# Features of batch 0 made during the last cross batch, and ScalarE making the diagonals, in a gated cross-attention and mixture-of-experts kernel

## The chip, the cores and the metric

The kernel runs on one core of one Trainium2 chip. The metric is the device time of one execution in microseconds (us); the median of the runs counts. TensorE is PE in the profile (its weight loads PEld), VectorE is DVE, ScalarE is ACT, GpSimd is POOL, and SyncE (SP) issues most of the DMAs.

## The reference, cut to what matters

Sixteen batches of x (100 rows of 512) attend to a context of 722 rows of 512. The change is in this first half. `Batt` weights the rows of x by a softmax over each row's largest similarity, so `hc_bar` is one row of 512 for each batch.

```python
Sim = (hc @ w1)[:, :, None] + (hq @ w2)[:, None, :] + einsum('bid,bjd->bij', hc * w3, hq) + b_sim[0]
hq_hat = einsum('bij,bjd->bid', softmax(Sim, axis=2), hq)
Batt = softmax(max(Sim, axis=2), axis=1)
hc_bar = einsum('bi,bid->bd', Batt, hc)[:, None, :]
feats = concatenate([hc, hq_hat, hc * hq_hat, hc * hc_bar], axis=-1)
x = x + tanh(g_xattn) * (feats @ W_qv + b_qv)
```

Here hc is the layer norm of x and hq the context. Behind it come a layer norm, an attention over 16 heads and a mixture of 8 experts with the two best for each row, which the change does not touch.

## The kernel before

The work runs in four stages, one behind the other: cross attention (to about 262 us), projection of the features (to about 422), attention with routing (to about 700), experts (to the end). Each engine has its own program, written out by hand, and engines meet in semaphores; there is no planner. `over_batches` gives batches 0 and 1, then a loop over pairs, then the last two. A product of fp32 precision is made of three matmuls on operands split into a high part (rounded to fp32r) and a low part (the rest).

The cross stage handles one batch at a time. TensorE (`cross`) makes the similarities, transposes the context of the next batch, and sums hq in six chunks (L1028). In the last batch three small steps of the softmax over rows, `pool_step`, stand between those chunks; VectorE and ScalarE do the parts between them and end with `pool_w`, the weights Batt of all batches. The hq rows, normalised on ScalarE (L801), are transposed back on TensorE (L983) and copied to `fT` by `hq_features` (L761). `fT` keeps, for each batch, hc and hq with the features on the partitions.

The projection multiplies 12 chunks of features (4 of hc, 4 of hq, 4 of their product) with W. The fourth part of W, which belongs to hc * hc_bar, is not given own features: hc_bar scales its rows, and it is added to the first part: We = W_hc + hc_bar * W_bar. So each batch has a We of its own, 4 chunks of 128x512. The steps of batch b, with the engine that does each:

- diagonal (VectorE, `diag_of`, L1362): ident scaled by column b of `pool_w`. A matmul with ones (TensorE, `weights_of`, L1040, the "eb" matmul) spreads the weights over the partitions.
- mean row (VectorE, `mean_row`, L1368, L1371): hc times the weights, then a sum, which gives `hcb`.
- scaling (ScalarE, `scale_w`, L820): We = W_bar times `hcb`, four chunks. It waits for all four Wel of the batch before.
- addition (GpSimd, `effective_w`, L706): We += W_hc, four chunks, each with both inputs in SBUF.
- Weh (ScalarE, L839) and Wel (VectorE, L1425): high and low part, four each. Weh waits for `y_done` of the batch before, since it has one buffer.
- features: product (VectorE, `product`, L1377), high parts (ScalarE, `round_first`, L812, and `round_second`, L825), low parts (VectorE, `low_features`, L1383, L1386), in two buffers.
- products (TensorE, `project`, L1060 to L1062): 24 matmuls on W's own parts, then 12 on Weh and Wel, into one of two PSUM banks. `weights_of(b + 1)` runs ahead of them.
- residual (VectorE, `residual`, L1410, L1412, L1416): bias, gate, sum into x, statistics.

ScalarE's order in batch b of the projection is: four Weh of b, the two high parts of b + 1, the four scalings of b + 1. VectorE's order is: product and mean row of b + 1, four Wel of b, low parts of b + 1, diagonal of b + 2, residual of b - 1. In the last but one batch VectorE has no diagonal to make and adds eight aggregates and one short instruction (`row_stats`, L1258 and L1260).

## Time and profile before

| what | value |
|---|---|
| median of 3 runs | 1206.15 us (1201.63 to 1206.44) |
| profiled execution, its own time | 1205.7 us |
| its span, first to last instruction | 1204.0 us |
| mean granted TensorE clock | 0.969 of 2.4 GHz |
| busy: TensorE, VectorE, ScalarE, GpSimd | 1096.7, 855.0, 580.1, 263.2 us |

The span starts at 0, and all times below are counted from it. A row of the timeline gives the start, the length, the engine, the line and the instructions that it merges; what stands in brackets is how long the engine had stood idle and which instruction released it. A length runs from the start of the first merged instruction to the end of the last, with any wait for a shared resource inside.

### The profile page before, as it was taken

What the parts mean: (1) busy time and instruction counts of PE and PEld (TensorE: products, weight loads), DVE (VectorE), ACT (ScalarE), POOL (GpSimd) and SP (SyncE); (2) the same over time, 40 slices, a digit from 0 to 9 for tenths busy, and PEclk for the clock granted to TensorE, in tenths of its full rate; (3) what the DMA queues carried; (4) which work ended last, traced back from release to release, by engine and by line L of the source; (5) the groups of instructions that cost most, each with busy time, mean ns of one, the idle gap of its engine ahead of it and who ended that gap; (6) DMA issues with size and microseconds to landing.
All of it is one profiled execution on the core that took longest, in us unless ns stands there. A gap on an engine that the chain in (4) does not pass through costs nothing.

```text
span 1204.0 us, 21177 instructions
## 1 busy us (share of the span) xinstructions
PE 1096.7 (91%) x6788; PEld 901.0 (75%) x6788; DVE 855.0 (71%) x2006; ACT 580.1 (48%) x1292; POOL 263.2 (22%) x221
## 2 busy tenths in 40 slices
PE   3999999969999989999999829999999999999993
PEld 3666666636666668887877629989989999998992
DVE  3765555538999966766666558878888887888881
ACT  1344444445666534444444325645555564565560
POOL 1032000015666701222222221111111111111111
PEclk8999999988999999999999959999999999999997
DMA  7343333449990000110003277688688778878754
GB/s 211 103 134 134 98 98 98 149 59 355 380 356 0 0 12 15 29 27 27 19 22 99 75 224 250 208 252 250 209 257 240 235 220 243 252 208 263 234 135 126
DMA packets 124080, 189.77 MB, mean 158 GB/s; under 512 B 35032, under 2 KB 36284, under 8 KB 123976
## 3 DMA queue, kind: packets, MB, share of 16 engines
q1 hardware_dynamic: 113134, 169.27, 42.1%
q0 software_dynamic: 10496, 19.18, 8.5%
q10 hardware_dynamic: 410, 0.82, 0.2%
q8 instruction: 21, 0.34, 0.1%
q14 instruction: 19, 0.16, 0.0%
HBM read 137.02 MB, written 55.49 MB: 160 GB/s over the span
## 4 chain that ended last, share of the span: by engine, by line
PE 67%; DVE 12%; ACT 6%; DMA 5%; issue 5%; SPq 2%; POOL 1%; DVEq 1%; ACTq 0%; POOLq 0%
PE bank L1028 7%; PE bank L1221 6%; PE bank L1223 6%; PE bank L1222 6%; PE bank L1237 6%; PE bank L1239 6%; PE bank L1238 6%; DMA ctx<-in_ctx_dram 5%; PE bank L1113 4%; DVE Wel L1425 3%; PE bank L1187 3%; PE bank L1081 2%; PE bank L1090 2%; PE bank L1129 2%; ACT att L860 2%
## 5 line engine op out<-in xcount | busy, mean ns | idle before, releaser
L1221 PE MATMUL bank<-mTh,w1l 128*128 128x256 f32 x640 | 182.3, 285 | 4.7 <-DVE w1l L1624 4.7
L1223 PE MATMUL bank<-mTh,w1h 128*128 128x256 f32 x640 | 182.2, 285 | 0.0
L1222 PE MATMUL bank<-mTl,w1h 128*128 128x256 f32 x640 | 182.2, 285 | 0.0
L733 POOL DMA_INDIRECT total<-y_t,row_i x40 | 66.3, 1658 | 419.9 <-DVE y_t L1651 390.5
L930 ACT ACTIVATE w2h<-raw 128x512 fp32r<-128x512 f32 x160 | 99.7, 623 | 109.8 <-PE bank L1239 108.1
L706 POOL TENSOR_TENSOR We<-We,W_hc 128x512 f32<-128x512 f32 x64 | 100.1, 1596 | 214.4 <-ACT We L820 214.4
L1221 PEld LDWEIGHTS bank<-mTh,w1l 128*128 128x128 f32 x640 | 124.0, 194 | 5.8 <-issue 5.1
L1237 PE MATMUL bank<-w2h,h1l 128*128 128x512 f32 x320 | 126.4, 395 | 0.0
L1239 PE MATMUL bank<-w2h,h1h 128*128 128x512 f32 x320 | 124.7, 390 | 0.0
L1222 PEld LDWEIGHTS bank<-mTl,w1h 128*128 128x128 f32 x640 | 124.0, 194 | 0.7
L1238 PE MATMUL bank<-w2l,h1h 128*128 128x512 f32 x320 | 124.5, 389 | 0.0
L1223 PEld LDWEIGHTS bank<-mTh,w1h 128*128 128x128 f32 x640 | 123.9, 194 | 0.0
L933 ACT ACTIVATE h1f<-bank,b_t 128x256 f32<-128x256 f32 x160 | 75.8, 474 | 78.6 <-PE bank L1223 78.6
L1661 DVE TENSOR_TENSOR w2l<-raw,w2h 128x512 fp32r<-128x512 f32 x160 | 109.6, 685 | 1.1 <-ACT w2h L930 0.9
L1624 DVE TENSOR_TENSOR w1l<-raw,w1h 128x512 fp32r<-128x512 f32 x160 | 99.6, 685 | 0.0
L1028 PE MATMUL bank<-ctx,probT 128*100 128x512 f32 x192 | 88.5, 609 | 7.5 <-ACT probT L788 7.5
L860 ACT ACTIVATE att<-bank,nsmax 100x100 f32<-100x100 f32 x256 | 63.5, 361 | 58.0 <-DVE nsmax L1461 57.7
L911 ACT ACTIVATE w1h<-raw 128x512 fp32r<-128x512 f32 x160 | 85.4, 629 | 0.0
L1301 DVE TENSOR_TENSOR ctxTl<-bank,ctxTh 128x512 fp32r<-128x512 f32 x96 | 58.6, 650 | 28.6 <-ACT ctxTh L746 28.4
L719 POOL DMA_INDIRECT lists<-mla,x_row_i x32 | 33.9, 1061 | 198.2 <-DVE x_row_i L1566 193.3
L976 PE MATMUL bank<-ident,ctx 128*128 128x128 f32 (+1 forms) x384 | 50.3, 276 | 26.0 <-DMA ctx<-in_ctx_dram 25.4
L1666 DVE TENSOR_TENSOR h1l<-h1f,h1h 128x256 fp32r<-128x256 f32 x160 | 68.1, 426 | 5.5
(206 smaller groups left out, 2334.8 us busy)
## 6 DMA issues: line engine op xcount, KB each, us to landing
raw<-in_L_ffn_w_dram SPq DMA_DIRECT2D x40, 1024.0 KB, 8.1
raw<-in_L_ffn_w_dram SPq DMA_DIRECT2D x20, 2048.0 KB, 9.1
lists<-zeros SPq DMA_DIRECT2D x12, 2560.0 KB, 21.3
ctx<-in_ctx_dram SPq DMA_DIRECT2D x16, 768.0 KB
xs<-lists SPq DMA_DIRECT2D x20, 512.0 KB, 8.0
ctx<-in_ctx_dram SPq DMA_DIRECT2D x16, 512.0 KB
b_t<-in_L_ffn_b_dram SPq DMA_DIRECT2D x20, 256.0 KB, 8.1
total<-x_all SPq DMA_DIRECT2D x1, 3200.0 KB
```

What stands on the lines that cost most here:

```text
L706: pool.tensor_tensor(We[:, c, :], We[:, c, :], W_hc[:, c, :], ALU.add).then_inc(We_done, 1)
L860: ins = act.activation(att[u][:, h, :], bank[2 * u + h // 4][0:S, (h % 4) * S:(h % 4 + 1) * S], ACT.Exp, bias=nsmax[u][:, h:h + 1])
L930: act.activation(w2h[:, f, :], raw2[:, f, :], ACT.Copy).then_inc(w2h_done, 1)
L1028: t = nc.tensor.matmul(bank[5][0:S, :], probT[0:r, j, :], ctx[p][0:r, j, :], start=(j == 0), stop=(j == JC - 1))
L1221: nc.tensor.matmul(bank[f % 2][:, 0:TR], wl, mTh[p][:, c, :], start=(c == 0), stop=False)
L1222: nc.tensor.matmul(bank[f % 2][:, 0:TR], wh, mTl[p][:, c, :], start=False, stop=False)
L1223: m = nc.tensor.matmul(bank[f % 2][:, 0:TR], wh, mTh[p][:, c, :], start=False, stop=(c == KC - 1))
L1237: nc.tensor.matmul(bank[4 + w][:, :], hl, w2h[:, f, :], start=(f == 0), stop=False)
L1238: nc.tensor.matmul(bank[4 + w][:, :], hh, w2l[:, f, :], start=False, stop=False)
L1239: m = nc.tensor.matmul(bank[4 + w][:, :], hh, w2h[:, f, :], start=False, stop=(f == FC - 1))
L1624: dve.tensor_tensor(w1l[:, part[0], part[1]], raw1[:, i, :], w1h[:, part[0], part[1]].bitcast(F32), ALU.subtract).then_inc(w1l_done, 1)
L1661: dve.tensor_tensor(w2l[:, f, :], raw2[:, f, :], w2h[:, f, :].bitcast(F32), ALU.subtract) \
```

## The change

ScalarE makes the diagonals (`weighted_ident`), with the same scale in a copy of the identity. The features of batch 0 (product, high parts, low parts) are made between the steps of the last cross batch, on the engines that made them before. On TensorE the order at the handover is new: ones matmul of batch 0, the products of 4 chunks of batch 0, the transposes of batch 15, ones matmul of batch 1, the other products. The wait for the split W moves ahead of all this. On ScalarE the scaling of batch 0 comes before the hq features of batch 15, and diagonal b + 2 is made after the scalings of b + 1. Weh, b_qv_b and y_b lie elsewhere in SBUF. `round_first`, `scale_w`, `round_second`, `product` and `low_features` stay as they are and are only defined earlier; they are cut here.

```diff
@@ -220,14 +220,16 @@
         cursor[0] = region_b
         wqk = place("wqk", [P, KC, 2 * LAT])
         wv = place("wv", [P, KC, LAT])
+        Weh = place("Weh", [P, KC, D], F32R)
+        b_qv_b = place("b_qv_b", [S, D])
+        y_b = place("y_b", [S, D])
+        assert cursor[0] <= region_b + 2 * JC * D * 4
+        cursor[0] = region_b + 2 * JC * D * 4
         fh = [place(f"fh{i}", [P, NF, S], F32R) for i in range(2)]
         fl = [place(f"fl{i}", [P, NF, S], F32R) for i in range(2)]
         prod = place("prod", [P, KC, S])
         We = place("We", [P, KC, D])
-        Weh = place("Weh", [P, KC, D], F32R)
         Wel = place("Wel", [P, KC, D], F32R)
-        b_qv_b = place("b_qv_b", [S, D])
-        y_b = place("y_b", [S, D])
         end = max(end, cursor[0])
 
         cursor[0] = region_s
@@ -761,6 +763,34 @@
+            def round_first(nb, q):
...
+            def weighted_ident(nb):
+
+                act.wait_ge(pool_d, 1)
+                act.wait_ge(eb_done, nb)
+                act.activation(diag[:, :], ident[0:S, 0:S], ACT.Copy, scale=pool_w[:, bass.ds(nb, 1)]) \
+                    .then_inc(diag_done, 1)
+
             def cross(b, p):
                 last = isinstance(b, int) and b == B - 1
                 if not (isinstance(b, int) and b == 0):
@@ -791,9 +821,11 @@
                     high_ctxT(b + 1, (4, 5))
                     high_aT(b + 1)
                 else:
-
+                    round_first(0, 0)
+                    round_second(0, 0)
                     act.wait_ge(pool_c, 1)
                     act.activation(pool_e[:, :], pool_e[:, :], ACT.Exp).then_inc(pool_exp, 1)
+                    weighted_ident(0)
                 apart(act, pool_const)
                 act.wait_ge(inv_done, b + 1)
                 act.wait_ge(probT_ps, 2 * b + 2)
@@ -801,34 +833,11 @@
                 act.activation(hqn[:, 0:D], bank[5][0:S, :], ACT.Copy, scale=prob_inv[:, 0:1]).then_inc(hqn_sb, 1)
 
             over_batches(act, cross)
-            hq_features(B - 1)
-
-            def round_first(nb, q):
...
-            act.wait_ge(pool_d, 1)
+
             act.wait_ge(W_hc_loaded, 32)
             scale_w(0, 0)
-            round_first(0, 0)
-            round_second(0, 0)
+            hq_features(B - 1)
+            weighted_ident(1)
 
             def project(b, p):
@@ -841,6 +850,8 @@
                     round_first(b + 1, 1 - p)
                     round_second(b + 1, 1 - p)
                     scale_w(b + 1, 1 - p)
+                if not (isinstance(b, int) and b >= B - 2):
+                    weighted_ident(b + 2)
 
             over_batches(act, project)
@@ -1032,25 +1043,14 @@
                 t.then_inc(hq_ps, 1)
 
             over_batches(pe, cross)
-            hq_transposes(B - 1)
 
             def weights_of(nb):
 
                 pe.wait_ge(diag_done, nb + 1)
                 nc.tensor.matmul(bank[2][:, 0:S], ones[0:S, :], diag[:, :], start=True, stop=True).then_inc(eb_done, 1)
 
-            weights_of(0)
-
-            def project(b, p):
-                pe.wait_ge(w_split, 2 * NS)
-                pe.wait_ge(fh_highhalf, b + 1)
-                pe.wait_ge(fl_highhalf, b + 1)
-
-                if not (isinstance(b, int) and b < 2):
-                    pe.wait_ge(y_biased, b - 1)
-                if not (isinstance(b, int) and b == B - 1):
-                    weights_of(b + 1)
-                for k in (*range(KC, NF), *range(KC)):
+            def products(b, p, chunks):
+                for k in chunks:
                     if k >= KC:
                         wh, wl = Wh[:, k - KC, :], Wl[:, k - KC, :]
                     else:
@@ -1060,7 +1060,27 @@
                     nc.tensor.matmul(bank[p][0:S, :], fl[p][:, k, :], wh, start=(k == KC), stop=False)
                     nc.tensor.matmul(bank[p][0:S, :], fh[p][:, k, :], wl, start=False, stop=False)
                     t = nc.tensor.matmul(bank[p][0:S, :], fh[p][:, k, :], wh, start=False, stop=(k == KC - 1))
-                t.then_inc(y_done, 1)
+                if chunks[-1] == KC - 1:
+                    t.then_inc(y_done, 1)
+
+            pe.wait_ge(w_split, 2 * NS)
+            weights_of(0)
+
+            def project(b, p):
+                pe.wait_ge(fh_highhalf, b + 1)
+                pe.wait_ge(fl_highhalf, b + 1)
+
+                if not (isinstance(b, int) and b < 2):
+                    pe.wait_ge(y_biased, b - 1)
+                if isinstance(b, int) and b == 0:
+                    products(b, p, range(KC, 2 * KC))
+                    hq_transposes(B - 1)
+                    weights_of(1)
+                    products(b, p, (*range(2 * KC, NF), *range(KC)))
+                else:
+                    if not (isinstance(b, int) and b == B - 1):
+                        weights_of(b + 1)
+                    products(b, p, (*range(KC, NF), *range(KC)))
 
             over_batches(pe, project)
@@ -1345,31 +1365,6 @@
...
-
-            def diag_of(nb):
-                dve.wait_ge(eb_done, nb)
-                dve.tensor_scalar(diag[:, :], ident[0:S, 0:S], pool_w[:, bass.ds(nb, 1)], None, ALU.mult) \
-                    .then_inc(diag_done, 1)
...
@@ -1386,12 +1381,29 @@
                 dve.tensor_tensor(fl[q][:, 2 * KC:NF, :], prod[:, :, :], fh[q][:, 2 * KC:NF, :].bitcast(F32),
                                   ALU.subtract).then_inc(fl_highhalf, 1)
 
-            diag_of(0)
+            own(dve.tensor_tensor(rmax[:, :], rowsim_all[:, :], nmax_all[:, :], ALU.subtract))
+            dve.tensor_scalar(rmax[:, :], rmax[:, :], b_sim_b[0:S, :], None, ALU.add).then_inc(pool_a, 1)
+            dve.wait_ge(hq_sb, 1)
+            product(0)
+            dve.wait_ge(pool_ps, 1)
+            own(dve.tensor_reduce(pool_max[:, :], bank[0][0:B, 0:S], axis=AX.X, op=ALU.max))
+            dve.tensor_copy(pool_maxb[:, :], pool_max[:, :].to_broadcast([B, S])).then_inc(pool_b, 1)
+            low_features(0, 0)
+            dve.wait_ge(pool_ps, 2)
+            dve.tensor_tensor(pool_e[:, :], rmax[:, :], bank[0][0:S, 0:B], ALU.subtract).then_inc(pool_c, 1)
+            dve.wait_ge(pool_ps, 3)
+            own(dve.reciprocal(pool_w[:, :], bank[0][0:S, 0:B]))
+            dve.tensor_tensor(pool_w[:, :], pool_w[:, :], pool_e[:, :], ALU.mult).then_inc(pool_d, 1)
+            def mean_row(nb, q):
+
+                dve.wait_ge(eb_done, nb + 1)
+                dve.tensor_tensor(scaled[:, :, :], fT[:, nb, 0:KC, :], bank[2][:, 0:S].rearrange("p (o s) -> p o s", o=1)
+                                  .to_broadcast([P, KC, S]), ALU.mult).then_inc(scaled_done, 1)
+                dve.wait_ge(scaled_done, nb + 1)
+                dve.tensor_reduce(hcb[q][:, :], scaled[:, :, :], axis=AX.X, op=ALU.add).then_inc(hcb_done, 1)
+
             mean_row(0, 0)
             dve.wait_ge(hq_sb, B)
-            product(0)
-            diag_of(1)
-            low_features(0, 0)
             dve.wait_ge(bqv_loaded, 16)
             dve.wait_ge(gate_done, 1)
@@ -1426,8 +1438,6 @@
                         .then_inc(Wel_done, 1)
                 if not (isinstance(b, int) and b == B - 1):
                     low_features(b + 1, 1 - p)
-                if not (isinstance(b, int) and b >= B - 2):
-                    diag_of(b + 2)
                 if not (isinstance(b, int) and b == 0):
                     residual(b - 1, 1 - p)
                 if isinstance(b, int) and b == B - 2:
```

## Rows read from the trace of the kernel before

**Rows 1.** The page: its span, and busy us, share and instructions of each engine.
```profile
span 1204.0 us, 21177 instructions
...
PE 1096.7 (91%) x6788; PEld 901.0 (75%) x6788; DVE 855.0 (71%) x2006; ACT 580.1 (48%) x1292; POOL 263.2 (22%) x221
```

**Rows 2.** Busy by stage: us, busy us and (x instructions) of PE, PEld, DVE, ACT, POOL; granted clock; DMA.
```profile
250.00:283.00 33.00, 21.13 (x75) 12.63 (x74) 15.35 (x27) 13.40 (x26) 10.47 (x8) 0.74 0.56 150
...
283.00:430.00 147.00, 137.44 (x612) 97.34 (x611) 135.52 (x215) 90.44 (x145) 92.90 (x59) 0.99 0.55 200
```

**Rows 3.** Timeline of a steady projection batch, and the last scaling: start, length, engine, line.
```profile
297.78 2.57 ACT L820 ACTIVATE We<-W_bar,hcb 128x512 f32<-128x512 f32 x4 [0.54 <-DVE Wel L1425]
...
298.58 6.24 POOL L706 TENSOR_TENSOR We<-We,W_hc 128x512 f32<-128x512 f32 x4 [3.21 <-ACT We L820]
...
299.05 1.30 DVE L1362 TENSOR_SCALAR diag<-ident,pool_w 100x100 f32<-100x100 f32 x1
...
302.92 0.75 DVE L1377 TENSOR_TENSOR prod<-fT 128x400 f32 x1
...
304.67 2.51 DVE L1425 TENSOR_TENSOR Wel<-We,Weh 128x512 fp32r<-128x512 f32 x4
...
304.86 0.63 ACT L839 ACTIVATE Weh<-We 128x512 fp32r<-128x512 f32 x1 [0.96 <-POOL We L706]
...
307.22 2.57 ACT L820 ACTIVATE We<-W_bar,hcb 128x512 f32<-128x512 f32 x4 [0.53 <-DVE Wel L1425]
...
410.98 2.57 ACT L820 ACTIVATE We<-W_bar,hcb 128x512 f32<-128x512 f32 x4 [0.59 <-DVE Wel L1425]
```

**Rows 4.** Timeline of TensorE: the eb matmuls of two batches.
```profile
284.32 0.36 PE L1040 MATMUL bank<-diag,ones 100*128 100x100 f32 x2
...
292.83 0.36 PE L1040 MATMUL bank<-diag,ones 100*128 100x100 f32 x2
```

**Rows 5.** By source line: three additions of batch 0, and all diagonals (ns min/median/max).
```profile
L706 POOL TENSOR_TENSOR We<-We,W_hc x3: 1266/1271/1276, 266.6 to 269.0; 128x512 f32<-128x512 f32 x3
...
L1362 DVE TENSOR_SCALAR diag<-ident,pool_w x16: 268/1307/1311, 262.4 to 402.8; 100x100 f32<-100x100 f32 x16
```

**Rows 6.** Timeline of the handover from the cross stage to the projection.
```profile
254.76 0.26 ACT L788 ACTIVATE probT<-pair 82x100 f32<-82x100 f32 x1
...
261.67 1.08 PE L1028 MATMUL bank<-ctx,probT 82*100 82x512 f32 x2
...
262.36 0.27 DVE L1362 TENSOR_SCALAR diag<-ident,pool_w 100x100 f32<-100x100 f32 x1
...
264.02 0.39 PE L1040 MATMUL bank<-diag,ones 100*128 100x100 f32 x2
...
265.54 0.57 DVE L1377 TENSOR_TENSOR prod<-fT 128x400 f32<-128x400 f32 x1
...
265.74 2.56 ACT L820 ACTIVATE We<-W_bar,hcb 128x512 f32<-128x512 f32 x4 [1.01 <-DVE hcb L1371]
...
271.09 1.63 DVE L1386 TENSOR_TENSOR fl<-prod,fh 128x400 fp32r<-128x400 f32 x1
...
272.98 0.72 PE L1040 MATMUL bank<-diag,ones 100*128 100x100 f32 x2 [8.57 <-DVE fl L1386]
```

**Rows 7.** Busy by stretches of 2 us before the handover (columns as in rows 2).
```profile
252.00:254.00 2.00, 0.34 (x4) 0.34 (x5) 0.90 (x4) 1.40 (x3) 0.00 (x0) 1.00 0.03 0
...
254.00:256.00 2.00, 1.32 (x6) 0.60 (x5) 0.15 (x1) 0.84 (x4) 0.00 (x0) 0.77 0.03 0
```

**Rows 8.** Timeline of the last projection batch.
```profile
415.35 1.06 DVE L1260 TENSOR_SCALAR var_eps<-mv 100x8 f32<-100x8 f32 x1
...
416.33 1.88 DVE L1425 TENSOR_TENSOR Wel<-We,Weh 128x512 fp32r<-128x512 f32 x3
...
419.40 0.63 ACT L839 ACTIVATE Weh<-We 128x512 fp32r<-128x512 f32 x1 [2.34 <-POOL We L706]
```

**Rows 9.** By source line: the third and fourth addition of the last batch (ns min/median/max).
```profile
L706 POOL TENSOR_TENSOR We<-We,W_hc x2: 1299/2158/3017, 415.1 to 416.3; 128x512 f32<-128x512 f32 x2
```

More of the change, by code:

```diff
@@ L762, in hq_features, with scale_w, round_second @@
                                ACT.Copy).then_inc(hq_sb, 1)
+            def round_first(nb, q):
+                if not (isinstance(nb, int) and nb < 2):
+                    act.wait_ge(y_done, nb - 1)
+                apart(act, pool_const)
+                act.wait_ge(hq_sb, nb + 1)
+                act.activation(fh[q][:, 0:2 * KC, :], fT[:, nb, :, :], ACT.Copy).then_inc(fh_lowhalf, 1)
+            def scale_w(nb, q):
+                act.wait_ge(hcb_done, nb + 1)
+                if not (isinstance(nb, int) and nb == 0):
+                    act.wait_ge(Wel_done, KC * nb)
+                for c in range(KC):
+                    act.activation(We[:, c, :], W_bar[:, c, :], ACT.Copy, scale=hcb[q][:, c:c + 1]) \
+                        .then_inc(W_scaled, 1)
+            def round_second(nb, q):
+                act.wait_ge(prod_done, nb + 1)
+                act.activation(fh[q][:, 2 * KC:NF, :], prod[:, :, :], ACT.Copy).then_inc(fh_highhalf, 1)
+            def weighted_ident(nb):
[3 more added lines that the diff above has]
+                    .then_inc(diag_done, 1)
             def cross(b, p):
@@ L803, in _ @@
             over_batches(act, cross)
-            hq_features(B - 1)
-            def round_first(nb, q):
-                if not (isinstance(nb, int) and nb < 2):
-                    act.wait_ge(y_done, nb - 1)
-                apart(act, pool_const)
-                act.wait_ge(hq_sb, nb + 1)
-                act.activation(fh[q][:, 0:2 * KC, :], fT[:, nb, :, :], ACT.Copy).then_inc(fh_lowhalf, 1)
-            def scale_w(nb, q):
-                act.wait_ge(hcb_done, nb + 1)
-                if not (isinstance(nb, int) and nb == 0):
-                    act.wait_ge(Wel_done, KC * nb)
-                for c in range(KC):
-                    act.activation(We[:, c, :], W_bar[:, c, :], ACT.Copy, scale=hcb[q][:, c:c + 1]) \
-                        .then_inc(W_scaled, 1)
-            def round_second(nb, q):
-                act.wait_ge(prod_done, nb + 1)
-                act.activation(fh[q][:, 2 * KC:NF, :], prod[:, :, :], ACT.Copy).then_inc(fh_highhalf, 1)
-            act.wait_ge(pool_d, 1)
             act.wait_ge(W_hc_loaded, 32)
             scale_w(0, 0)
-            round_first(0, 0)
-            round_second(0, 0)
+            hq_features(B - 1)
+            weighted_ident(1)
             def project(b, p):
```

17 lines of the change are left out of this document (removed).

## The prediction

> **What bounds the kernel now.** I read the page first: TensorE is 91% busy in a span of 1204.0 us [rows 1]. The change touches only the end of the cross stage and the projection, so I then asked for busy times by stage. In the handover (250 to 283 us) TensorE is busy 21.1 of 33 us at a mean granted clock of 0.74; in the projection (283 to 430) it is busy 137.4 of 147 and VectorE 135.5 [rows 2]. Both can give something, so I read the timeline of one steady batch.
>
> There ScalarE's We scaling starts at 297.78 and 307.22, and for the last batch at 410.98 [rows 3], so a batch takes (410.98 - 297.78) / 12 = 9.43 us. I call this a round. TensorE alone needs less: 292.83 - 284.32 = 8.51 us lie between the eb matmuls of two batches without a stall, 0.23 per product with 36 of them [rows 4]. The round is a loop over three engines: scaling starts; 0.80 us later GpSimd's four additions (6.24); 0.04 later the fourth rounding of Weh (304.86); then ScalarE's two feature roundings, after which it is free at 307.22 - 0.53 = 306.69; then it waits 0.53 us for VectorE's fourth Wel [rows 3]. The reader is to see that VectorE begins the four Wel only at 304.67, when the additions are nearly over, because its queue is full. That looks like the thing to relieve.
>
> The next view spoils this. A GpSimd addition takes 1.27 us when VectorE leaves it alone, and VectorE's diagonal takes 0.268 us at its shortest but 1.307 at the median [rows 5]. In the round the additions take 6.24 instead of 4 x 1.27 = 5.08, and the diagonal, issued at 299.05, ends at 300.35, about when the first addition does [rows 3]. So additions exclude the diagonal, and also VectorE's instructions with two SBUF inputs (Wel, low parts, product, residual), as the last round will show. I call what they take in turns the pair. 1.04 us of the diagonal is waiting for it; it holds the pair itself for no more than 0.27.
>
> **The change, part by part.** *Allocation:* Weh, b_qv_b and y_b move to where ctx1 lay, and the features to where the split context lay, free once the last similarity is done. No time by itself.
>
> *Features of batch 0 in the last cross batch.* ScalarE is done with its last probT copy at 255.02 [rows 6], and both it and VectorE then mostly wait for TensorE's hq products until 262.75. The product (0.57), the two high roundings (1.83 less the Weh's 0.63, so 1.2) and the two low parts fit there [rows 3, 6]. Cost: nothing; without that cover about 3 us.
>
> *ScalarE makes the diagonal.* It never showed this form. Nearest rows: a copy of 82x100 at 0.26 us; above it a scaled copy of 512 columns, 2.57 / 4 = 0.64; below it nothing is free, so 0.15. I take 0.25, the same width [rows 3, 6]. For batch 0 it starts at 262.4 as VectorE's does, so the ones matmul can run at 262.85, behind the last hq product (261.67 + 1.08), instead of 264.02: 1.17 us earlier. The first scaling then starts at 265.74 - 1.17 = 264.6 [rows 6].
>
> *Order on TensorE.* Today it idles 8.57 us until the low features, and goes on at 272.98 [rows 6]. Now 12 products start at 263.2 and take 2.8 us at the full clock; then come the transposes of batch 15; then it waits for diagonal 1, which is queued on ScalarE behind the four scalings (264.6 + 2.5 = 267.1) and the copy of the hq features (0.5): 267.9. TensorE stands from 266.3 to 267.9. The other 24 products (5.7) and 12 on Weh and Wel (2.8) end project(0) at 276.5 instead of 284.3 [rows 4]. A fall of the clock in that gap would add up to 2 us: it fell at 254 to 256, after TensorE had mostly stood from 252 [rows 7].
>
> What counts is when rounds start. Additions of batch 0 run from 265.4; the product holds them up by about 0.45 and three Wel by 1.75 (below), so they end at 265.4 + 5.0 + 2.2 = 272.5, and the second scaling starts 1.8 later, at 274.2. Batch 1 has no residual in its round, which would hold the pair about as long as a Wel (1.88 / 3 = 0.6), so it takes 9.8 and the third scaling starts at 284.0.
>
> *The round R after it.* Here I had to choose. Taking 1.3 us from VectorE brings its four Wel forward by as much, to 303.4: then the third addition is just ending and the fourth is next. The trace has such a case in the last batch, for which there is no diagonal today. A short instruction waits for the pair at 415.35; three Wel start at 416.33 and take 1.88 together, each at its normal pace; and the fourth addition, issued at 416.3, takes 3.017, so 1.75 late [rows 8, 9]. Only then can the fourth Weh (419.40) and the fourth Wel follow. VectorE comes earlier and pushes the addition on which everything waits behind three Wel. The sum: 0.80 to the first addition; additions 6.24 + 1.75, less 0.2, because ScalarE no longer waits for Wel before it scales, so that the first addition meets less of the low part: 7.8; 0.04; and 306.69 - 304.86 = 1.83 until ScalarE is free. R = 0.80 + 7.8 + 0.04 + 1.83 = 10.5; the last batch's own numbers (419.40 - 410.98 = 8.42, + 1.83 = 10.25, with no product in the way [rows 3, 8]) put it nearer 10.3. I take 10.4, against 9.43. TensorE's 8.5 and ScalarE's work (about 6.6 with the diagonal) are below that. Diagonal b+2 is ready 2.8 us after a scaling start, and TensorE stands some 1.9 us per round for it.
>
> The Trainium skill has a rule on this: "SBUF — State Buffer", section "Who interferes with whom", says that a VectorE instruction with two SBUF inputs and a GpSimd instruction that reads SBUF block each other for the whole instruction, and that issue order decides who waits. The diagonal's 1.3 us agree. Read strictly, it speaks for rival A, since the addition is issued before the second Wel.
>
> Does the first Wel come ahead of the fourth addition? Today it is issued 0.15 us before an addition ends (304.67 against 298.58 + 6.24 = 304.82), 1.75 behind the product, which itself had to wait for an addition's end [rows 3]. The same distance would hold one addition earlier. So I say yes.
>
> *Sum.* The last scaling starts at 284.0 + 13 x 10.4 = 419.2, against 410.98: +8.2 us, the handover's gain inside (third start today: 297.78 - 9.4 = 288.4). What follows the last scaling is as today. The profiled execution took 1205.7 us for its span of 1204.0; 1205.7 + 8.2 = 1213.9. The median of the runs is 0.45 above it, so 1214.
>
> **Rivals.** Within 0.5% (about what a measurement of this kernel can tell from no change) is 1200.1 to 1212.2.
>
> A. *GpSimd slips in between two Wel.* For it: in the handover the second low part, issued right behind the first, took 1.63 us [rows 6], because an addition went between them. The hold of three Wel is against it. If it happens after the first Wel, the fourth addition comes 1.2 us sooner: R = 9.1 to 9.4. Second scaling at 273, third at 282.4, last at 282.4 + 13 x 9.3 = 403.3: -7.7, so 1198.5 (1196 to 1200). This is the faster side, and it decides below R = 9.45.
>
> B. *The loop stays about as long* (R 9.4 to 9.7: the addition gets in after the second Wel, or the engines settle in today's order) and only the handover pays: third scaling at 283.5, last at 405.7 to 409.6: 1201 to 1205.
>
> C. *VectorE's relief is paid in full*, as the busy shares alone would say. Then ScalarE's chain bounds, R = 9.43 - 0.53 = 8.9, third at 282.0, last at 397.7: -13, so 1193. The pair speaks against it: four Wel (2.5) and the additions (5.08) fill 7.6 us, and low parts, product and residual want it too.
>
> D. *The clock.* With 1.9 us of standing per round TensorE might fall to 0.50, the 1.2 GHz level. Its 8.5 us would become some 16 and the round with it, up to 70 us in all. A gap of about that length preceded the fall in rows 7; a single fall would be absorbed by the standing time.
>
> **How the numbers follow.** Forecast 0.50, A 0.22, B 0.15, C 0.10, D 0.03. In the forecast R from 10.2 to 10.6 gives 1211.4 to 1216.6, its own range; a fifth of its chance lies below 1212.2. Slower: 0.40 of it and D less a little of the edge, 0.41. Faster: 0.18 of A, C 0.10 and an edge of B, 0.30. Same: the rest, 0.29. The range, 1195 to 1217, leaves out C, D and the outer edges.
>
> **What would show it.** Right: scaling starts 10.2 to 10.6 apart; the fourth addition of each round at about 3.0 us; ScalarE's fourth Weh waiting for GpSimd over 2 us; VectorE idle before its fourth Wel; first products near 263.2 at clock 1.0, and project(0) over near 276.5; the diagonal at 0.2 to 0.3 on ScalarE. Wrong: additions all below 1.8 us (A or C); TensorE's batches 8.5 to 8.9 apart (C); a granted clock of the projection below 0.9 (D). If the diagonal costs 0.64 on ScalarE, TensorE starts 0.4 later in each round, which its standing time still covers.

## The result, and the profile after

The changed kernel takes 1200.53 us in the median of 8 runs (1196.67 to 1202.08), the kernel before 1207.03 in 8 runs beside it. The ratio is 0.9948, with a 95% interval from 0.993 to 0.9965: faster, by about the 0.5% that can be told from no change. Set beside other kernels it gave 0.9935 [0.9916, 0.9955] in another six runs. The forecast was 1214, slower. The profiled execution took 1199.11 us.

The page of the changed kernel (span; busy us, share and instructions of each engine; the chain that ended last). They answer to [rows 1].
```profile
span 1197.4 us, 21178 instructions
...
PE 1098.1 (92%) x6788; PEld 901.1 (75%) x6788; DVE 854.1 (71%) x1990; ACT 583.5 (49%) x1308; POOL 269.4 (22%) x221
...
PE 67%; issue 8%; POOL 6%; ACT 6%; DMA 6%; DVE 3%; SPq 2%; ACTq 0%; POOLq 0%; DVEq 0%
PE bank L1039 7%; PE bank L1241 6%; PE bank L1242 6%; PE bank L1243 6%; POOL We L708 6%; PE bank L1257 6%; PE bank L1259 6%; PE bank L1258 6%; PE bank L1133 5%; DMA ctx<-in_ctx_dram 5%; PE bank L1207 3%; PE bank L1110 2%; PE bank L1149 2%; PE bank L1101 2%; ACT att L871 2%
```
The chain now holds GpSimd's additions (POOL We L708, 6%): POOL has 6% of it and DVE 3%, where the page of before has POOL 1% and DVE 12%. The stages of [rows 2], after the change (us; busy us of PE, PEld, DVE, ACT, POOL; granted clock):
```profile
250.00:283.00 33.00, 26.93 (x108) 16.02 (x107) 21.52 (x34) 20.42 (x40) 13.69 (x10) 0.95 0.57 149
283.00:430.00 147.00, 136.48 (x599) 95.80 (x598) 134.72 (x204) 90.38 (x166) 95.81 (x57) 0.98 0.55 200
```
TensorE works 26.9 of the 33 us of the handover instead of 21.1, at a granted clock of 0.95 (full level, 2.4 GHz) instead of 0.74. The handover's timeline, which answers to [rows 6]:
```profile
253.24 0.26 ACT L818 ACTIVATE probT<-pair 82x100 f32<-82x100 f32 x1
253.37 0.88 ACT L772 ACTIVATE fh<-fT 128x800 fp32r<-128x800 f32 x1
...
255.71 0.97 DVE L1378 TENSOR_TENSOR fl<-fT,fh 128x800 fp32r<-128x800 f32 x1
...
260.17 1.08 PE L1039 MATMUL bank<-ctx,probT 82*100 82x512 f32 x2
...
261.38 0.44 PE L1050 MATMUL bank<-diag,ones 100*128 100x100 f32 x2
...
263.13 2.56 ACT L780 ACTIVATE We<-W_bar,hcb 128x512 f32<-128x512 f32 x4 [1.07 <-DVE hcb L1403]
...
266.40 0.47 PE L1050 MATMUL bank<-diag,ones 100*128 100x100 f32 x2 [1.47 <-ACT diag L791]
```
The features of batch 0 are ready at 257, in time in which both engines waited before, and TensorE's first products follow the last hq product at once. The last hq product ends at 260.17 + 1.08 = 261.25 (262.75 before), and it is the point from which I count, because the cross stage ends at 259.0 in one profile and at 262.75 in another. The third scaling starts at 280.48, 19.23 behind it (before: 288.39 - 262.75 = 25.64), the last one at 401.31, 140.06 behind it (before: 410.98 - 262.75 = 148.23). So 6.4 us come from the handover and 1.8 from the 13 rounds behind it: (401.31 - 280.48) / 13 = 9.29 a round, against 9.43.

Part of the 6.4 us is the clock. In the kernel before TensorE stood for 8.57 us [rows 6], and the granted clock was 0.50 (the 1.2 GHz level) from 266 to 278 us. Before, two stretches of 2 us (columns as in [rows 2]) and ScalarE's first Weh of batch 1; then the handover of the changed kernel:
```profile
266.00:268.00 2.00, 0.00 (x0) 0.00 (x0) 0.29 (x2) 2.00 (x4) 1.40 (x2) 0.50 0.89 170
276.00:278.00 2.00, 2.00 (x6) 1.37 (x5) 2.00 (x4) 0.59 (x1) 0.00 (x0) 0.50 1.03 372
284.52 2.19 ACT L839 ACTIVATE Weh<-We 128x512 fp32r<-128x512 f32 x4 [4.54 <-PE bank L1062]
...
263.00:283.00 20.00, 16.50 (x74) 11.35 (x73) 16.11 (x21) 15.66 (x28) 13.69 (x10) 1.00 0.91 237
```
Before, the first 12 products behind the pause followed each other at 0.43 us instead of 0.23, so batch 0 was done about 12 x 0.2 = 2.4 us later, and the Weh of batch 1 waited 4.54 us for it, on the way to the third scaling. My estimate from these rows is that some 2 of the 6.4 us are the clock's and the rest is order; no run has the one without the other.

A steady round after the change (answers to [rows 3]):
```profile
299.06 2.57 ACT L780 ACTIVATE We<-W_bar,hcb 128x512 f32<-128x512 f32 x4
299.87 6.63 POOL L708 TENSOR_TENSOR We<-We,W_hc 128x512 f32<-128x512 f32 x4 [2.65 <-ACT We L780]
301.11 0.95 DVE L1424 SCALAR_TENSOR_TENSOR x_all<-y_b,tg,x_all 100x512 f32 x1
301.54 0.36 ACT L791 ACTIVATE diag<-ident,pool_w 100x100 f32<-100x100 f32 x1
302.28 0.69 DVE L1428 BATCH_NORM_STATS2 stats<-x_all  x1 [0.22 <-DVE x_all L1424]
302.90 0.75 DVE L1372 TENSOR_TENSOR prod<-fT 128x400 f32 x1
303.57 0.56 DVE L1400 TENSOR_TENSOR scaled<-fT,bank 128x400 f32<-128x400 f32 x1
304.16 0.57 DVE L1403 TENSOR_REDUCE hcb<-scaled 128x4 f32<-128x400 f32 x1
304.65 3.61 DVE L1437 TENSOR_TENSOR Wel<-We,Weh 128x512 fp32r<-128x512 f32 x4
306.54 0.63 ACT L848 ACTIVATE Weh<-We 128x512 fp32r<-128x512 f32 x1 [1.07 <-POOL We L708]
307.07 0.86 ACT L772 ACTIVATE fh<-fT 128x800 fp32r x1
307.84 0.52 ACT L785 ACTIVATE fh<-prod 128x400 fp32r<-128x400 f32 x1
308.29 0.73 ACT L780 ACTIVATE We<-W_bar,hcb 128x512 f32<-128x512 f32 x1
```
Here ScalarE scales right behind its feature roundings, without the 0.53 us for the fourth Wel. But the additions now take 6.63 instead of 6.24, and the four Wel 3.61 us instead of about 2.5. Where those 1.1 us are shows the timeline of single instructions, VectorE's first two Wel and GpSimd's fourth addition:
```profile
304.65 0.71 DVE L1437 TENSOR_TENSOR Wel<-We,Weh 128x512 fp32r<-128x512 f32 x1
304.77 1.74 POOL L708 TENSOR_TENSOR We<-We,W_hc 128x512 f32<-128x512 f32 x1
305.28 1.78 DVE L1437 TENSOR_TENSOR Wel<-We,Weh 128x512 fp32r<-128x512 f32 x1
```
The fourth addition gets in behind the *first* Wel, and the second one waits for it. In the last batch it does not; there the changed kernel does what the kernel before did [rows 8, 9]:
```profile
406.67 1.88 DVE L1437 TENSOR_TENSOR Wel<-We,Weh 128x512 fp32r<-128x512 f32 x3
406.68 3.02 POOL L708 TENSOR_TENSOR We<-We,W_hc 128x512 f32<-128x512 f32 x1
409.73 0.63 ACT L848 ACTIVATE Weh<-We 128x512 fp32r<-128x512 f32 x1 [2.34 <-POOL We L708]
```
Right behind the last scaling all is as before: the first hsT copy comes 13.07 us later (414.38), before 13.06. From the last scaling's start to the end of the span the fourteen profiles of this case lie between 793.0 (the kernel before, the shortest) and 800.2 us. That goes in part with the granted clock where the attention ends and the experts begin: from 260 to 330 us behind the last scaling it is 0.76 on average in the kernel before and in e4 (793.0 and 793.8 us) and 0.71 in the changed kernel and in e1 (796.1 and 796.8). So single spans are worth 3 us either way; the stages below are compared by their timelines and the kernels by their ratios.

### The profile page after: what moved, and what is told of

It is laid out like the page before. It is cut to its first block, busy times and chain, and to the rows that moved or that the text cites. A ratio compares the mean times of both kernels' runs of the same rounds, so it can differ in the third digit from the quotient of the medians.

```text
span 1197.4 us, 21178 instructions
## 1 busy us (share of the span) xinstructions
PE 1098.1 (92%) x6788; PEld 901.1 (75%) x6788; DVE 854.1 (71%) x1990; ACT 583.5 (49%) x1308; POOL 269.4 (22%) x221
## 4 chain that ended last, share of the span: by engine, by line
PE 67%; issue 8%; POOL 6%; ACT 6%; DMA 6%; DVE 3%; SPq 2%; ACTq 0%; POOLq 0%; DVEq 0%
PE bank L1039 7%; PE bank L1241 6%; PE bank L1242 6%; PE bank L1243 6%; POOL We L708 6%; PE bank L1257 6%; PE bank L1259 6%; PE bank L1258 6%; PE bank L1133 5%; DMA ctx<-in_ctx_dram 5%; PE bank L1207 3%; PE bank L1110 2%; PE bank L1149 2%; PE bank L1101 2%; ACT att L871 2%
## 5 line engine op out<-in xcount | busy, mean ns | idle before, releaser
L708 POOL TENSOR_TENSOR We<-We,W_hc 128x512 f32<-128x512 f32 x64 | 106.2, 1690 | 200.3 <-ACT We L780 200.3
```

What stands on the lines that cost most here:

```text
L708: pool.tensor_tensor(We[:, c, :], We[:, c, :], W_hc[:, c, :], ALU.add).then_inc(We_done, 1)
```

## The experiments

**The two halves alone.** e1_handover has the new order and allocation but leaves the diagonals on VectorE; e2_diagonal is the kernel before with ScalarE's diagonals.
```
e1  -  act: weighted_ident(nb) and its calls
    +  dve: def diag_of(nb) ...; diag_of(0); diag_of(1); diag_of(b + 2) behind low_features
e2  the reverse, in the kernel before
```


> The new handover alone: VectorE makes the diagonals again. Theory 1 (the gain is the earlier start of the rounds): scaling starts stay 9.4 us apart as before, the third scaling starts some 6 us earlier than before when counted from the last probT copy, and the time is 5 to 6 us below before, 1201 to 1202. Theory 2 (the gain comes from VectorE's relief in each round): under 2 us below before. The last two diagonals each wait for the pair, so the third scaling may lose up to 1 us against the whole change.

> ScalarE's diagonals alone, with the handover of before. Theory 1: rounds of 9.3 instead of 9.43, 13 of them, so 1.5 to 2 us below before, which can't be told from none. Theory 2: rounds near 8.9, 5 to 7 us below. What the prediction on record would say: rounds of 10.4, over 10 us above before.

Measured: e1 0.997 [0.9956, 0.9983], e2 0.9997 [0.9983, 1.001]. From the last hq product to the last scaling e1 takes 141.77 (-6.5 us) with rounds of 9.41 to 9.44; e2 146.33 (-1.9) with rounds of 9.23 and 9.36 in turn. Their sum is -8.4, and the whole change has -8.2. The handover's gain is that of the new order, with TensorE's early start, and the diagonal's is that of 0.14 us per round; neither needs the other. Moving the diagonal never made a round of 10.4, in either order of the handover.

The kernel times show less than the stage does. By its ratio e1 is 3.6 us faster (2.0 to 5.3), not the 5 to 6 that were expected or the 6.5 of the stage, and the whole change 6.3 us here and 7.8 in the other six runs, against 8.2. The stretch behind the last scaling takes it back in part (793.0 us before, 796.8 in e1, 796.1 after); whether the edits lengthen that stretch is open.

**Additions that read next to nothing.** e3_no_reads leaves out most of the addition of W_hc: it adds 8 of 512 columns and then clears a tile that nobody reads.
```
- pool.tensor_tensor(We[:, c, :], We[:, c, :], W_hc[:, c, :], ALU.add).then_inc(We_done, 1)
+ (pool.wait_ge: GpSimd waits for its own step before)
+ pool.tensor_tensor(We[:, c, 0:8], We[:, c, 0:8], W_hc[:, c, 0:8], ALU.add)
+ pool.memset(scratch[:, :], 0.0).then_inc(We_done, 1)
```


> The changed kernel with GpSimd's additions replaced by a sum over 8 columns and a memset of 960, about as long as one addition (1.2 us), so that GpSimd keeps its time but reads almost nothing: the sum W_hc + hc_bar * W_bar is left out for the other columns. Theory 1 (GpSimd's reads and VectorE's instructions with two SBUF inputs exclude each other, and the round is the sum of both): every Wel at 0.68 us, rounds at TensorE's own 8.5 to 8.6, so 13 x 0.7 = 9 us below the changed kernel. Rival (the chain scaling, addition, rounding bounds by its own length): GpSimd's four still take 5 us or more in a row, and the round stays above 9.

Measured: 0.986 [0.984, 0.9879]; rounds of 8.47 and 8.59, TensorE's own length. VectorE in it:
```profile
300.07 2.49 DVE L1441 TENSOR_TENSOR Wel<-We,Weh 128x512 fp32r<-128x512 f32 x4
...
303.95 0.90 POOL L712 MEMSET scratch<- 128x960 f32 x1
304.72 0.75 DVE L1428 SCALAR_TENSOR_TENSOR x_all<-y_b,tg,x_all 100x512 f32 x1 [0.17 <-DVE y_b L1426]
...
307.51 0.57 DVE L1404 TENSOR_TENSOR scaled<-fT,bank 128x400 f32<-128x400 f32 x1 [0.66 <-PE bank L1054]
```
GpSimd still takes some 5.5 us for its four steps (303.40 to 308.94), no less than four undisturbed additions (4 x 1.27 = 5.1 [rows 5]), yet VectorE waits for no engine but TensorE, 0.66 us per round. So VectorE's row of instructions takes 8.52 - 0.66 = 7.86 us by itself, and I take all above that in the other kernels as time in which an addition has the pair. GpSimd's steps are also 1.1 us shorter here than in the changed kernel (5.5 for 6.63), so e3 relieves both chains, that of VectorE and that of ScalarE and GpSimd.

**Another instruction ahead of the Wel.** e4_short_ts puts an 8-column instruction ahead of the four Wel. It takes 0.17 to 0.18 us in every steady round, beside additions too, so it doesn't wait for the pair.
```
+ dve.tensor_scalar(scratch[:, :], ones[:, 0:8], 1.0, None, ALU.mult)
  for c in range(KC): (the four Wel)
```


> The changed kernel with one short instruction of VectorE (a tensor_scalar over 8 columns) ahead of the four Wel in each batch, as the row statistics stood there in the last batch. Theory 1 (it is this short instruction that lets three Wel run in one block before the fourth addition, which misled the prediction): the fourth addition at about 3.0 us, rounds of 10.3, 12 us or more above the changed kernel. Rival (the last batch is special in another way): the addition still gets in after the first Wel, rounds of 9.3 to 9.4, within 2 us of the changed kernel.

Measured: 0.9962 [0.9947, 0.9977]; rounds 9.31 to 9.46, mean 9.38. In one round all four Wel follow the additions (305.82, 2.48 us together) while the product is the one caught (1.46 us), and this round is 9.46. In the other twelve the fourth addition gets in behind the first Wel, as in the changed kernel. In the last batch the block of three stayed. Who goes first moves the round by 0.1 us, not by 1. A steady round of e4, and its last batch:
```profile
314.07 0.68 DVE L1439 TENSOR_TENSOR Wel<-We,Weh 128x512 fp32r<-128x512 f32 x1
314.09 1.81 POOL L709 TENSOR_TENSOR We<-We,W_hc 128x512 f32<-128x512 f32 x1
314.67 1.78 DVE L1439 TENSOR_TENSOR Wel<-We,Weh 128x512 fp32r<-128x512 f32 x1
...
406.45 1.07 DVE L1281 TENSOR_SCALAR var_eps<-mv 100x8 f32<-100x8 f32 x1
407.45 3.10 POOL L709 TENSOR_TENSOR We<-We,W_hc 128x512 f32<-128x512 f32 x1
407.51 1.88 DVE L1439 TENSOR_TENSOR Wel<-We,Weh 128x512 fp32r<-128x512 f32 x3
```

**What makes the block of three in the last batch.** Ahead of it stand the row statistics of the first eight batches; e5_stats_late moves them behind the four Wel. a1_after is the changed kernel again, beside it.
```
- if b == B - 2: (wait; row_stats(0, B // 2))       behind residual(b - 1)
+ if b == B - 1: (wait; row_stats(0, B // 2))       behind the four Wel
```


> The changed kernel again, on the chip and beside the runs of the three kernels that follow, so that they can be set against it. Every theory expects what was measured: about 0.5% below the kernel before, rounds of 9.2 to 9.4 us, and in the last batch the first three low parts in a block with a fourth addition of 3.0 us.

> Only the last batch is touched: the row statistics of the first eight batches (8 aggregates and the 100x8 tensor_scalar of 1.06 us) go behind the four low parts of the last batch instead of ahead of them. The first low part then starts about 0.9 us earlier, while the third addition runs, not at the moment at which the fourth one starts. If the block of three low parts there comes of that coincidence (0.01 us between the two starts), the fourth addition falls from 3.02 to about 1.7, the fourth rounding comes 1.3 us earlier, and hsT with it, 0.5 to 1.3 us earlier relative to the last scaling. Rival (a last batch is always in that order, since nothing of a next batch stands around it): the block stays, three low parts at 0.6 us each and a fourth addition of 3.0. Against the kernel before: about 0.995 either way, the difference is to be seen in the profile.

Measured: 0.9935 [0.9916, 0.9955] and 0.9942 [0.9922, 0.9962], no difference. The last batch of e5, single instructions (Wel, third and fourth addition):
```profile
405.00 0.99 DVE L1437 TENSOR_TENSOR Wel<-We,Weh 128x512 fp32r<-128x512 f32 x1
405.40 1.74 POOL L708 TENSOR_TENSOR We<-We,W_hc 128x512 f32<-128x512 f32 x1
...
407.10 1.75 POOL L708 TENSOR_TENSOR We<-We,W_hc 128x512 f32<-128x512 f32 x1
```
The block is gone, the four additions take 6.76 instead of 7.58, and it is worth nothing, since the row statistics now stand ahead of the residual (first hsT 13.00 us behind the last scaling). So the block did hang on what stands ahead of the first Wel. In the last batch the first Wel and the fourth addition are issued 0.01 to 0.02 us apart (416.33 and 416.35 before, 406.67 and 406.68 after); in a steady round the first Wel is 0.12 ahead. That coincidence is not enough: in twelve steady rounds of e4 they are as close (314.07 and 314.09), and the addition gets in behind the first Wel; in its last batch the addition is even issued first, and three Wel go ahead of it. What the nine profiles with the block share is the short instruction of the row statistics ahead of the Wel, which had itself waited for the third addition: it takes 1.06 to 1.08 us in eight of them and 0.47 in e7. In e5, k1, k2 and e8, which have no such block, it takes 0.17. That this wait makes the block is not tested by itself.

**Which engine's chain is the round.** By now two readings stood: ScalarE's and GpSimd's chain (2.65 us and the four additions), or VectorE's row (7.86 and its waits). k1_fused and k2_fused take additions away and give VectorE one or two instructions instead:
```
+ dve.scalar_tensor_tensor(We[:, c, :], W_bar[:, c, :], hcb[q][:, c:c + 1], W_hc[:, c, :], ALU.mult, ALU.add)
- for c in range(KC):    (ScalarE's scalings, GpSimd's additions)
+ for c in range(3):     (k2: range(2))
```


> One of the four chunks of We is made by one VectorE scalar_tensor_tensor (W_bar times the column of hcb plus W_hc), right behind the four low parts; ScalarE scales three chunks, GpSimd adds three. Theory (the pair of shared reads is full all through a round, so a round is the sum of what holds it): 3 additions of about 1.14 instead of 4, and one more VectorE hold of about 0.75 beside today's 4.77, so 3.42 + 4.77 + 0.75 = 8.94, against 9.29; over 14 rounds 5 us less. Rival 1 (GpSimd's chain of four additions and the rounding behind it is what sets the round, whoever holds the pair): three additions of 1.66 take 1.6 us away, so the round falls to TensorE's own 8.52 and the gain is 10 us. Rival 2 (VectorE's instructions in a row set the round): one more instruction there makes the round 0.7 us longer, 10.0, and the kernel 10 us slower than the changed one.

> As the kernel above, but with two chunks by VectorE and two by GpSimd. Theory (sum of the holds): 2 x 1.14 + 4.77 + 1.50 = 8.55, as long as TensorE's own 8.52; but VectorE's own instructions then add up to about 7.8 + 1.5 = 9.3 us with what little they wait, so I expect the round between 8.6 and 9.3 and VectorE rather than the pair as what sets it. Rival 1 (GpSimd's chain alone): 8.52. Rival 2 (VectorE's row alone): 10.7.

Measured: k1 1.0017 [1.0001, 1.0032] with rounds of 10.03; k2 1.019 [1.0171, 1.0209] with rounds of 11.49. The sum of all holds fails: with one addition less GpSimd is free for 4.8 us in a round, and it doesn't help, for VectorE has no gap above 0.22 us. For k1 the rival with VectorE's row foretold 10.0; k2 is above even that (10.7), because two of its low-part instructions are now caught by an addition. In k1 one is; all of its low parts by source line (ns min/median/max):
```profile
L1393 DVE TENSOR_TENSOR fl<-prod,fh x16: 556/1670/1679, 257.6 to 412.3; 128x400 fp32r<-128x400 f32 x16
```

**Relief and load for VectorE.** e6_sum_act moves the sum over the samples to ScalarE, e7_two_stats does bn_stats twice; neither touches the pair.
```
e6  - dve.tensor_reduce(hcb[q], scaled, axis=AX.X, op=ALU.add)          (batches 1 to 15)
    (on ScalarE, between its third and fourth Weh:)
    + act.activation(scaled[:, c, :], scaled[:, c, :], ACT.Copy, accum_out=hcb[q][:, c:c + 1])   x4
e7  + dve.bn_stats(scratch[:, :], x_all[:, b, :])
```


> The changed kernel with one more piece of VectorE's row gone to ScalarE: from batch 1 on the sum over the 100 samples (tensor_reduce to hcb, 0.57 us, no second SBUF input, so no hold of the pair) is made by four 128x100 activations with accum_out between ScalarE's third and fourth rounding of We, where it waits 1.07 us for GpSimd. Theory, formed anew after the fused chunks (VectorE's row of instructions, the time that they wait for an addition included, is the round): 9.29 - 0.50 = 8.8, and if no addition gets in at one more place, over 14 rounds 6 to 7 us less than the changed kernel, about 0.989 of the kernel before. Rival (the pair of shared reads is full and its sum is the round): nothing is taken from the pair, the round stays at 9.2 to 9.3 and the ratio at 0.994. Second rival: ScalarE becomes late (four activations of about 0.25 to 0.3 us are longer than its wait of 1.07), the fourth rounding and the scaling come 0.1 us later, and the round is at most 9.4.

> The changed kernel with bn_stats of each batch of this stage done twice (the first result goes to an unused tile). That adds 0.62 us to VectorE's row and no hold of the pair. Theory (VectorE's row is the round): 9.29 + 0.62 = 9.9, 14 rounds 8.7 us more than the changed kernel, about 1.001 of the kernel before. Rival (the pair is full): the round stays at 9.3 and the ratio at 0.994, since what is added can lie beside an addition.

Measured: e6 0.9946 [0.9926, 0.9965] with rounds of 9.29, e7 0.9978 [0.9961, 0.9995] with rounds of 9.56. My theory of VectorE's row alone is wrong in both: relief of 0.57 gives nothing, load of 0.62 costs 0.27. In the changed kernel 2.65 + 6.63 = 9.28 us is the round too, so the chain of ScalarE and GpSimd has no slack either. In e6, the four Wel and the additions:
```profile
298.61 6.64 POOL L708 TENSOR_TENSOR We<-We,W_hc 128x512 f32<-128x512 f32 x4 [2.65 <-ACT We L780]
...
302.30 0.56 DVE L1411 TENSOR_TENSOR scaled<-fT,bank 128x400 f32<-128x400 f32 x1
302.79 4.22 DVE L1449 TENSOR_TENSOR Wel<-We,Weh 128x512 fp32r<-128x512 f32 x4
```
VectorE comes to its Wel 0.5 us sooner and waits that much longer in them (4.22 instead of 3.61).

**Relief for ScalarE.** The chain of ScalarE and GpSimd was left. e8_early_round moves both feature roundings into ScalarE's waits and lets each chunk be scaled by itself; k5_first_early moves only the first.
```
  for c in range(KC):                                   (ScalarE, project)
+     if c == 2: round_first(b + 1, 1 - p)              (k5: if c == 3)
+     if c == 3: round_second(b + 1, 1 - p)             (k5: stays behind the loop)
      act.wait_ge(We_done, KC * b + c + 1); (Weh)
+ in scale_w (e8 only): act.wait_ge(Wel_done, KC * (nb - 1) + c + 1) for each c
```


> The changed kernel with ScalarE's two feature roundings of the next batch (0.86 and 0.52 us) ahead of the third and of the fourth rounding of We, where ScalarE waits 0.95 and 1.07 us for GpSimd, and the scaling of a chunk waits only for the low part of that chunk. In the changed kernel a round is 2.65 us (first scaling to first addition 0.81, then the fourth rounding and the two feature roundings) and four additions (6.65). Theory A (this chain of ScalarE and GpSimd is the round, as the sum moved to ScalarE and the doubled bn_stats left it): 1.3 us of the 2.65 go, the chain is 8.0, TensorE's own 8.52 takes over, and the kernel is 10 us below the changed one, about 0.986 of the kernel before. Theory B (the pair of shared reads is full: additions of 1.14, the low parts, products and residual add up to about 9.3): GpSimd starts earlier and its additions wait longer, the round stays at 9.2 to 9.3 and the ratio at 0.994.

> The changed kernel with only ScalarE's first feature rounding (0.86 us) ahead of the fourth rounding of We, in the 1.07 us in which ScalarE waits there for GpSimd; the second one and the scaling, with its one wait for all four low parts, stay where they are. Reckoning by the chain of ScalarE and GpSimd: the second rounding ends 0.52 us behind the fourth rounding of We, the fourth low part 0.61 us behind it, so the scaling starts about 0.5 us earlier and the round is 8.8, the kernel 6 to 7 us below the changed one (0.989 of the kernel before). Reckoning by VectorE's row, which is without a gap in every kernel so far (7.85 us of its own work, and 1.1 us for each of its instructions that an addition gets ahead of: one in the changed kernel, three where both roundings were moved): an earlier first addition meets the low features instead of free time of the pair, a second instruction is held, and the round is 9.3 with at most one held and up to 10.4 with two. I take 9.3 to 9.6 as likelier than 8.8.

Measured: e8 1.0167 [1.0141, 1.0193] with rounds of 11.22; k5 0.9954 [0.9935, 0.9973] with rounds of 9.29 and scalings that now wait 0.7 us for the fourth Wel. Neither theory for e8 foretold a slower kernel. For k5 I had taken 9.3 to 9.6 as likelier than 8.8, and it came. VectorE in e8 has three instructions caught by an addition in each round, and no gap above 0.22 us:
```profile
301.82 3.59 DVE L1440 TENSOR_TENSOR Wel<-We,Weh 128x512 fp32r<-128x512 f32 x4
305.33 2.08 DVE L1381 TENSOR_TENSOR fl<-fT,fh 128x800 fp32r<-128x800 f32 x1
307.34 1.67 DVE L1384 TENSOR_TENSOR fl<-prod,fh 128x400 fp32r<-128x400 f32 x1
```
The scalings there come in two groups (three, then one), since each waits for its own Wel, and the four additions run from 303.40 to 310.14: over the Wel and over both low parts. e8 changes two things at once, the place of both roundings and what each scaling waits for; which of them costs the 1.9 us is not separated.

**All of them together.** VectorE's own work in a round is 7.86, plus or minus what the edit adds or takes; its waiting is the round less that. Beside it stands the same waiting read another way, from how much longer than undisturbed its instructions are (median or mean of a line, less 0.68 for a Wel, 0.98 and 0.56 for the low parts, 0.27 for the diagonal).
```
kernel   own work            round   waiting   whose instructions are long, us
before   7.86 + 0.2 = 8.1     9.43    1.4      diagonal 1.0
after    7.86                 9.29    1.4      second Wel 1.1
e3       7.86                 8.52    0        none; waits 0.66 for TensorE
e6       7.86 - 0.5 = 7.4     9.29    1.9      Wel 1.7
e7       7.86 + 0.6 = 8.5     9.56    1.1      Wel 1.0
e4       7.86 + 0.1 = 8.0     9.38    1.4      a Wel, once the product, 1.0
k1       7.86 + 0.7 = 8.5    10.03    1.5      low part 1.1
k2       7.86 + 1.35 = 9.2   11.49    2.3      two low parts 2.2
e8       7.86                11.22    3.4      Wel 1.1, two low parts 2.2
```
One instruction caught from its start by an addition costs VectorE about 1.1 us; in e6 the first Wel also meets the end of one (1.31 us instead of 0.68), which makes the 1.7. The 0.3 to 0.4 us that are left over in most rows lie in the product and the residual (0.76 and 0.95 us after, 0.56 and 0.75 in e3). The change has as many caught instructions in a round as before, one: the diagonal was the caught one, now the second Wel is. Both columns come from the same profile: the table says where VectorE's time goes, and does not foretell how many instructions an edit will have caught.

## Why the prediction was wrong

**The step that failed** is the term of R that I took from the last batch, that VectorE "comes earlier and pushes the addition on which everything waits behind three Wel": additions of 6.24 + 1.75 - 0.2 = 7.8 us and R = 10.4. The additions took 6.65 and R is 9.29. The premise of that step was right: VectorE does come earlier, and the first Wel is issued ahead of the fourth addition, by 0.12 us (I said 0.15). What doesn't follow is that the second and third go ahead of it too. One example, in a batch with row statistics ahead of it, stood for thirteen without them; e5 shows that the example itself goes away when those statistics do. The short instruction that waits for the pair at 415.35, which I named and passed over, is one thing that sets that batch apart from the steady rounds. The diagonal's own time [rows 5] and the second low part at 1.63 us [rows 6] were the nearer rows: in both one VectorE instruction waits for one addition.

The same term of 1.75 stood in the handover. The second scaling came 8.54 us behind the first and the third 8.81 behind that, where I had 9.6 and 9.8; that is the whole difference between 21.25 us from the last hq product to the third scaling, as forecast, and 19.23, as measured.

**Rival A was the case.** It gave R 9.1 to 9.4, the third scaling 282.4 - 262.75 = 19.65 us behind the last hq product and the last one 140.55; measured 9.29, 19.23 and 140.06. Its time was 1198.5, with 1196 to 1200; the median is 1200.53 and the other six runs gave 1199.31. I gave it 0.22, less than the traces bore out. The stated range of 1195 to 1217 holds the measured time only because it reached over A; that is no success of the forecast.

The rule of the Trainium skill that I weighed there ("SBUF — State Buffer", section "Who interferes with whom": issue order decides who waits) agrees with the steady round, where the addition is issued at 304.77, behind the first Wel and ahead of the second (305.28). It does not agree with the last batch, where the addition is issued at 406.68 and two Wel issued after it (407.27 and 407.87) go first, nor with that of e4, where three do. The measurement stands. The diagonal, which I set beside that rule, is a tensor_scalar of one tensor and a column: its 1.3 us show that it waits for an addition, not that two inputs are the reason. The second Wel, with its two tensors, is the case that fits.

**The other steps.**
- Features of batch 0 at no cost: right; they end at 257.2, four us before the last hq product does.
- The early start: right. Counted from the last hq product the ones matmul was forecast at +0.10 and came at +0.13, the first scaling at +1.85 and +1.88, the end of TensorE's standing at +5.15 and +5.15. No fall of the clock followed there (1.00 from 263 to 283). What the old order lost by its own fall of the clock, 0.50 until 278, stood nowhere in my working.
- The diagonal on ScalarE: 0.364 us (360 to 377), not 0.25, inside the bounds; it lies where ScalarE would wait anyway. A nearer row than the 82x100 copy stood on the page of before: ScalarE's 100x100 activation of the attention (att, L860), 0.361 us on average.
- End of project(0): I counted 24 + 12 products behind the standing, but 12 of the 36 had been done ahead of it; 273.5 would have been the working's own result, not 276.5. Counted from the last hq product that is 10.75 us; measured 11.6 (272.83). It was in no sum.
- TensorE's standing per round: 9.29 - 8.51 = 0.8, not 1.9, a consequence of R. The clock held at 0.98 over the stage; case D did not come.
- The fourth Weh waits 1.07 us for GpSimd, not over 2, and VectorE isn't idle ahead of its fourth Wel: both were named as signs, and both deny the forecast. The additions of the steady rounds take at most 1.76 us, as A or C wanted.
- What follows the last scaling is as before: right (13.07 and 13.06 us to the first hsT).

**What stays open.** Why a round settles at 9.29 and not at 9.0 is not derived. Relief of VectorE (e6) and of ScalarE (k5) both came back as waiting for the pair or for a Wel, and only e3, where GpSimd reads next to nothing, shortened it. Of the kernels that compute everything none is faster than the changed one beyond its interval.

## What to carry to other kernels

When VectorE's instructions with two SBUF inputs and GpSimd's additions alternate in a loop, count how many of the former are caught by an addition in a round: each costs nearly an addition's own time (here 1.1 us of 1.27). Relief in busy time alone may come back as waiting (e6, k5), while work added to a VectorE without gaps came in full (k1, 0.7 us). An order seen once, at the end of a loop or behind another instruction, is no model of the steady rounds; look for rows that show the same neighbours. Taking a stage's first products to where TensorE would stand anyway was worth 6.4 us in its stage, some 2 of them by the clock, and 3.6 in the kernel's time (e1); its times were foretold to 0.03 us up to the point where the pair came in.

## What the runs showed of the hardware

- A memset of 128x960 on GpSimd (0.90 us) beside VectorE's two-input instructions delays none of them: the four Wel take 2.49 us beside it, against 3.61 beside an addition. What catches these is the addition's reading, not that GpSimd works. A one-input instruction can be caught by the memset: in e3's last batch the 100x8 tensor_scalar of the row statistics took 0.73 us and ended with the memset (392.71 and 392.69), against 0.17 in k1.
- Moving two instructions of 0.86 and 0.52 us into waits of ScalarE, with a scaling for each chunk by itself, cost 1.9 us per round (e8), and the additions then met other instructions of VectorE. Moving the first alone cost and gained nothing (k5, 9.29). Filling a wait isn't free where the wait sets a phase.
- During TensorE's pause of 8.57 us the granted clock fell to 0.50 and stayed there until 278 us, and 12 products followed each other at 0.43 us instead of 0.23 (the kernel before).
- On ScalarE a 128x100 copy with accum_out comes as two instructions, 0.27 and 0.18 us; four of them follow each other at 0.27 us (304.12 to 305.29 in e6).
- A scaled 100x100 copy on ScalarE takes 0.364 us (SBUF to SBUF), the unscaled copy of 82x100 0.26 (from PSUM).
